# Graph layer's bias by TensorE, ELU joined from PSUM by two VectorE operations, and logits ahead of the transposes back

### What does this kernel compute?

```python
def _gcn_layer(x, W, b, edge_weight, edge_src, edge_dst):
    support = x @ W
    msgs = support[edge_src] * edge_weight[:, None]
    agg = jax.ops.segment_sum(msgs, edge_dst, num_segments=N_NODES)
    return agg + b
h = jax.nn.elu(_gcn_layer(x, W1, b1, edge_weight, edge_src, edge_dst))
h = jax.nn.elu(_gcn_layer(h, W2, b2, edge_weight, edge_src, edge_dst))
...
x = x + gnn(layernorm(x))
# feed-forward, on xf = layernorm(x)
H = jax.nn.gelu(xf @ W1 + b1, approximate=False)
probs = jax.nn.softmax(H @ Wg + bg, axis=-1)
assign = jnp.argmax(probs, axis=-1)
out = sum over e of where(assign == e, probs[:, e] * (H @ Wd[e] + bd[e]), 0)
x = x + out
```

### Which lines change?

The bias of a graph layer is no longer added by VectorE. TensorE adds it in PSUM with a product of a row of ones and the bias row ahead of the two Z products. VectorE then takes the positive part of `pZ` straight from PSUM; in layer 2 the same operation adds x. ScalarE reads `pZ` from PSUM for the negative part and writes the exponent to the other half of the same bank, from which VectorE joins the two. The separate maximum and the separate add of x are gone. The Z products now wait for the joined result (`s_elu`), not for the first VectorE operation (`s_zb`), since both halves of the ELU read `pZ`. The logits of the last two hidden tiles go to a free stretch of `pC` and are made before the two transposes back.

```diff
--- before.py
+++ after.py
@@ -245,7 +245,8 @@
         pG = pZ[0:NB, 0:P]
 
         pF = pC[:, :].rearrange("p (b n) -> p b n", b=2)[:, :, 0:PERB * PG].rearrange("p b (c g) -> p b c g", g=PG)
-        pLG = pZ[:, C + KC * W:C + KC * W + NX]
+        pLG = pC[:, 512 - NX:512]
+        pE = pZ[:, C:2 * C]
 
         def group_sum(u):
             at = u % 2 * C
@@ -304,7 +305,6 @@
         s_zneg = [sem(f"Z_negative_part_{l}") for l in range(2)]
         s_elu = [sem(f"elu_ready_{l}") for l in range(2)]
         s_free = [sem(f"elu_store_done_{l}") for l in range(2)]
-        s_eln = [sem(f"elu_step_{l}") for l in range(2)]
         s_h1st = sem("h1_stored")
         s_x1st = sem("x1_stored")
         s_xb = sem("x_block_loaded")
@@ -645,9 +645,9 @@
 
                 act.wait_ge(s_zb[layer], j + 2)
                 act.wait_ge(s_elu[layer], j + 1)
-                act.activation(zneg[:, :], zb[:, :], ACT.Relu, scale=-1.0).then_inc(s_zneg[layer], 1)
+                act.activation(zneg[:, :], pZ[:, 0:C], ACT.Relu, scale=-1.0).then_inc(s_zneg[layer], 1)
                 act.wait_ge(s_zneg[layer], j + 1)
-                act.activation(zexp[:, :], zneg[:, :], ACT.Exp, scale=-1.0).then_inc(s_zexp[layer], 1)
+                act.activation(pE, zneg[:, :], ACT.Exp, scale=-1.0).then_inc(s_zexp[layer], 1)
 
             def tick1(j, h):
                 if flows(0, j):
@@ -959,28 +959,29 @@
                 v.scalar_tensor_tensor(out=xnmr[:, :], in0=xmv[:, :, 0], scalar=-1.0, in1=xrstd[:, :],
                                        op0=ALU.mult, op1=ALU.mult).then_inc(s_xnmr, 1)
 
-            def z_biased(layer, j):
+            def z_positive(layer, j):
 
                 dve.wait_ge(s_z[layer], j + 1)
                 dve.wait_ge(s_zexp[layer], j + 1)
                 dve.wait_ge(s_elu[layer], j + 1)
-                v.tensor_tensor(zb[:, :], pZ[:, 0:C], brow[:, layer * C:(layer + 1) * C], ALU.add)\
-                 .then_inc(s_zb[layer], 1)
+                if layer == 0:
+                    v.tensor_scalar(zb[:, :], pZ[:, 0:C], 0.0, None, ALU.max).then_inc(s_zb[0], 1)
+                else:
+                    dve.wait_ge(s_xb, 16 * (j + 1))
+                    v.scalar_tensor_tensor(out=zb[:, :], in0=pZ[:, 0:C], scalar=0.0, in1=xb,
+                                           op0=ALU.max, op1=ALU.add).then_inc(s_zb[1], 1)
 
             def elu(layer, j, to):
 
-                dve.wait_ge(s_zneg[layer], j + 1)
-                v.tensor_scalar(zb[:, :], zb[:, :], 0.0, None, ALU.max).then_inc(s_eln[layer], 1)
-                if layer == 0:
-                    dve.wait_ge(s_free[0], j + 1)
-                dve.wait_ge(s_eln[layer], j + 1)
+                dve.wait_ge(s_free[layer], j + 1)
+                dve.wait_ge(s_zb[layer], j + 2)
                 dve.wait_ge(s_zexp[layer], j + 2)
-                return v.scalar_tensor_tensor(out=to, in0=zexp[:, :], scalar=-1.0, in1=zb[:, :],
-                                              op0=ALU.add, op1=ALU.add)
+                v.scalar_tensor_tensor(out=to, in0=pE, scalar=-1.0, in1=zb[:, :],
+                                       op0=ALU.add, op1=ALU.add).then_inc(s_elu[layer], 1)
 
             def tick1(j):
-                z_biased(0, j)
-                elu(0, j, hout).then_inc(s_elu[0], 1)
+                z_positive(0, j)
+                elu(0, j, hout)
 
             bc = Steps(dve, s_tick)
 
@@ -996,9 +997,9 @@
                                 lgpart[:, 1, :], ALU.add).then_inc(s_lg, 1)
 
             def tick2(j, between=None):
-                bc.base, bc.n = 3 * j, 0
+                bc.base, bc.n = 2 * j, 0
                 if flows(1, j):
-                    z_biased(1, j)
+                    z_positive(1, j)
                 logits_before(j)
                 if between:
                     between()
@@ -1013,8 +1014,6 @@
                     dve.wait_ge(s_gelu, j + 1)
                     v.tensor_tensor(hid, pB[:, :].rearrange("p (k n) -> p k n", k=KH),
                                     b1col[:, :].unsqueeze(2).to_broadcast([P, KH, P]), ALU.add).then_inc(s_hb, 1)
-                if flows(1, j):
-                    bc.then(elu(1, j, zb[:, :]))
                 if flows(2, j):
 
                     dve.wait_ge(s_std2, j + 2)
@@ -1023,10 +1022,8 @@
                     v.tensor_scalar(xn2, x1, bmv[:, 0:1], bstd[:, 1:2], ALU.subtract, ALU.mult).then_inc(s_xn2, 1)
                 if flows(1, j):
 
-                    dve.wait_ge(s_xb, 16 * (j + 1))
-                    dve.wait_ge(s_free[1], j + 1)
                     dve.wait_ge(s_xn2, j + 2)
-                    v.tensor_tensor(x1, zb[:, :], xb, ALU.add).then_inc(s_elu[1], 1)
+                    elu(1, j, x1)
                     dve.wait_ge(s_elu[1], j + 2)
                     bc.then(v.bn_stats(bstat[:, :], x1), own=True)
                     v.bn_aggr(bmv[:, :], bstat[:, :]).then_inc(s_var2, 1)
@@ -1396,9 +1393,10 @@
 
                 wg = (wg1, wg2)[layer]
                 pe.wait_ge(s_stage[layer], j + 2)
-                pe.wait_ge(s_zb[layer], j + 2)
+                pe.wait_ge(s_elu[layer], j + 2)
+                mm(pZ[:, 0:C], ones[0:1, :], brow[0:1, layer * C:(layer + 1) * C], start=True, stop=False)
                 for k in range(KC):
-                    last = mm(pZ[:, 0:C], stage[:, k, :], wg[:, k, :], start=(k == 0), stop=(k == KC - 1))
+                    last = mm(pZ[:, 0:C], stage[:, k, :], wg[:, k, :], start=False, stop=(k == KC - 1))
                 last.then_inc(s_z[layer], 1)
 
             def tick1(j):
@@ -1413,17 +1411,15 @@
                 for m in range(FUSED):
                     mm(pF[:, m // PERB, m % PERB, :], HT[:, m, :], identg[:, m, :], start=True, stop=True)
 
+                for m in range(FUSED, KH):
+                    last = mm(pLG, HT[:, m, :], identg[:, m, P:PG], start=(m == FUSED), stop=(m == KH - 1))
+                last.then_inc(s_log, 1)
                 if flows(3, j):
                     pe.wait_ge(s_xTc, j + 2)
                 for m in range(FUSED, KH):
                     at = C + (m - FUSED) * P
                     last = nc.tensor.transpose(pT[:, at:at + P], HT[:, m, :], ident[:, :])
                 last.then_inc(s_hback, 1)
-                if flows(1, j):
-                    pe.wait_ge(s_zb[1], j + 2)
-                for m in range(FUSED, KH):
-                    last = mm(pLG, HT[:, m, :], identg[:, m, P:PG], start=(m == FUSED), stop=(m == KH - 1))
-                last.then_inc(s_log, 1)
                 if flows(3, j):
 
                     pe.wait_ge(s_hb, j + 2)
```

### What does the profiler show before the change?

The page is one execution under the profiler, slowest core; times in us unless marked ns, Lnnn a source line. Parts: engine busy times, 40 slices in busy tenths (PEclk is TensorE's granted clock), DMA queues, the critical chain, the costliest instruction groups (busy, mean ns, idle before and its releaser), DMA issues.

```text
span 5618.5 us, 84378 instructions
## 1 busy us (share of the span) xinstructions
PE 3603.9 (64%) x21407; PEld 3294.0 (59%) x21408; DVE 2113.4 (38%) x7179; ACT 1217.8 (22%) x2041; POOL 3284.0 (58%) x3464
## 2 busy tenths in 40 slices
PE   4555544555555555557667667677677677669998
PEld 3554444454454444546666666666666666667777
DVE  6663323232223222324334433334333434354332
ACT  4551110000000000013223222222222222232111
POOL 5666556666666666555555565655555655524655
PEclk6666676666666666668777777777777777779999
DMA  4543333333333333223333333333333333335544
GB/s 152 167 153 95 89 91 95 93 95 95 94 97 95 93 95 97 88 79 103 106 112 113 111 115 107 115 111 110 111 110 106 115 107 115 104 114 166 161 154 136
DMA packets 248026, 626.78 MB, mean 112 GB/s; under 512 B 66279, under 2 KB 113014, under 8 KB 247358
## 3 DMA queue, kind: packets, MB, share of 16 engines
q0 software_dynamic: 173664, 491.88, 29.8%
q1 hardware_dynamic: 69646, 103.75, 5.1%
q10 hardware_dynamic: 4176, 26.61, 1.2%
HBM read 519.22 MB, written 103.73 MB: 111 GB/s over the span
## 4 chain that ended last, share of the span: by engine, by line
PE 44%; issue 30%; another core or an unknown queue 9%; DVE 8%; DVEq 5%; DMA 2%; ACT 2%; POOL 1%; ACTq 0%; POOLq 0%; SPq 0%
PE pA L1391 21%; PE pB L1432 14%; PE pZ L1401 3%; DVE S L864 3%; PE pC L1414 3%; DMA aggT<-pay_scratch,ids 2%; DVE LG L927 1%; DVEq L864 1%; PE pA L1544 1%; DVEq L890 1%; DVE aggT L915 1%; PE pZ L1425 1%; DVEq L915 1%; ACT rows L703 0%
## 5 line engine op out<-in xcount | busy, mean ns | idle before, releaser
L1391 PE MATMUL pA<-S,rows 128*128 128x96 f32 x12544 | 1842.0, 311 | 1002.1 <-issue 709.3
L1391 PEld LDWEIGHTS pA<-S,rows 128*128 128x128 f32 x12544 | 1789.1, 227 | 1073.6 <-issue 1065.6
L550 POOL DMA_INDIRECT rows<-h_scratch,idx x1564 | 1488.5, 952 | 1121.2 <-issue 424.2
L550 POOL DMA_INDIRECT rows<-xn_scratch,idx x1296 | 1227.4, 947 | 729.2 <-issue 363.1
L1432 PE MATMUL pB<-work,w 128*128 128x128 f32 x3232 | 794.1, 384 | 707.7 <-issue 700.4
L1432 PEld LDWEIGHTS pB<-work,w 128*128 128x128 f32 x3232 | 660.6, 282 | 835.6 <-issue 834.8
L864 DVE TENSOR_SCALAR S<-iota_p,tdst,twgt 128x96 f32<-128x96 f32 x3136 | 844.5, 351 | 267.1 <-issue 256.5
L915 DVE TENSOR_TENSOR aggT<-aggT,pA 128x192 f32 x784 | 278.3, 355 | 1367.5 <-remote 844.0
L967 DVE TENSOR_TENSOR zb<-pZ,brow 128x256 f32<-128x256 f32 x198 | 84.1, 425 | 1141.3 <-issue 697.7
L673 ACT ACTIVATE work<-pC 128x768 f32<-128x768 f32 x103 | 83.4, 810 | 1458.2 <-remote 1449.4
L1544 PE MATMUL pA<-aggT,work 128*128 x1680 | 386.9, 384 | 9.2 <-DVE work L1321 7.3
(11 more groups left out here) (200 smaller groups left out, 2603.4 us busy)
## 6 DMA issues: line engine op xcount, KB each, us to landing
pay_scratch<-work SPq DMA_DIRECT2D x98, 512.0 KB
rows<-h_scratch,idx POOLq DMA_INDIRECT x1564
rows<-xn_scratch,idx POOLq DMA_INDIRECT x1296
work<-in_x_dram ACTq DMA_DIRECT2D x15, 896.0 KB
xn_scratch<-work ACTq DMA_DIRECT2D x14, 896.0 KB
h_scratch<-work SPq DMA_DIRECT2D x98, 128.0 KB
pay_scratch<-work SPq DMA_DIRECT2D x98, 128.0 KB
work<-in_x_dram SPq DMA_DIRECT2D x97, 128.0 KB
```

What stands on the lines that cost most here:

```text
L550: pool.indirect_dma_start(rows[:, s, t, :], None, source, bass.IndirectOffsetOnAxis(at, 0))\
L1391: last = mm(to[:, k * W:(k + 1) * W], rows[:, slot, t, k * P:(k + 1) * P], Sx[:, t, :], start=(t == 0), stop=(t == T - 1))
```

### What were the times without the change?

| | us |
| --- | --- |
| median of 3 executions | 5640.34 |
| lowest and highest | 5606.52 and 5642.44 |
| the profiled execution | 5620.25 |
| its span | 5618.5 |
| TensorE matmul busy | 3603.9 (64%) |
| GpSimd busy | 3284.0 (58%) |
| VectorE busy | 2113.4 (38%) |
| ScalarE busy | 1217.8 (22%) |

### What was predicted before the run?

The prediction took TensorE's instruction stream to bound the kernel. Nearly 50 us for the second layer plus about 25 for the first, less some 30 for VectorE's waits and instructions, gave about +45 us: 5685 us, range 5590 to 5770 us.

### Faster or slower?

The kernel now needs 0.84% more time.

The changed kernel took 5671.13 us (median of 11 runs, 5654.37 to 5681.17) where the kernel before took 5627.06 us (11 runs, 5597.92 to 5647.64): ratio 1.0084, interval 1.0061 to 1.0106. By the ratio it is about 47 us slower; the two medians differ by 44 us. The profiled execution took 5679.21 us, with a span of 5677.5 us and a mean granted clock of 0.740.

A forecast was written before the change was run, and what follows sets the result against it.

The forecast's parts named there:

- TensorE leads where the change acts: Both layers: the path runs through TensorE's instruction stream; in the second layer VectorE sits idle 9.53 us awaiting group products.
- The product costs about 0.5 us a block in layer 2, 50 us: Second layer, ahead of each block's Z products: the bias product adds about 0.5 us in each of 98 steps, nearly 50 us.
- About 25 us in layer 1: First layer: the bias product is partly hidden behind TensorE's waits, so half the blocks are charged, about 25 us.
- VectorE's saved operations count almost nothing, some 30 us for waits and instructions where it does lead: VectorE's steps: about 0.7 us off each of 98 steps counts almost nothing; some 30 us is credited where VectorE leads.
- The new wait costs nothing: Z products awaiting the joined result: a second step is delayed about 1.3 us, but VectorE's matrices come later; nothing charged.
- The moved logits are well under 0.5 us: Logits made ahead of two transposes: the move changes well under 0.5 us a block.
- The way to the other side: VectorE's shorter step releases adds and matrices sooner: 69 us over 98 steps, about 5570 us; chance of over 1% faster 0.18.

### Why was the prediction right, and where its steps were not?

The time came out as forecast: 5671 us where 5685 was predicted, and 44 to 47 us more where 45 was. That it came so close was luck. Measured against a kernel that keeps all of VectorE's operations, the product costs 120 us where 75 was predicted, and VectorE's savings give back 80 us where 30 was: two terms of the sum were too small, and they cancelled.

**The main cause** is the bias product on TensorE. With that product alone added to the kernel before, the time went from 5611 to 5732 us, ratio 1.0206. With it alone taken out of the changed kernel, the time fell to 5610 us, ratio 0.9994. VectorE's fewer operations give back part of it: with all of them put back into the changed kernel, the ratio rose from 1.0084 to 1.0229.

- **"TensorE leads where the change acts."** Right for layer 2: in 2000 us of it no wait of TensorE that the profile lists was a wait for another engine, and with the product left out of layer 1 alone the ratio stayed at 1.0073.
- **"The product costs about 0.5 us a block in layer 2, 50 us."** Too small where VectorE keeps its operations: there the products of both layers cost 120 us (95 to 136). In the changed kernel the repeated times do not tell it from 50 us: the product in layer 2 alone takes the ratio from 0.9994 to 1.0073, 44 us (22 to 66). A single profile of each gives more, 2621 us against 2534 us without the product from the first add of layer 2 to the last, 87 us. In TensorE's stream of layer 2 a bias product takes 0.62 us (median of 98, from its first record to the first Z record) and a Z product 0.49 us (two of them 0.97 us), since the records overlap: more than the 0.5 us of the sum, less than the 0.95 us that two records add up to. A product with one row of weights is no cheaper than a full one. In the changed kernel's rows for the two source lines the columns are the shortest, median and longest duration in ns:

```profile
L1397 PEld LDWEIGHTS pZ<-brow,ones x392: 181/184/333, 450.0 to 5066.6; 1*128 1x128 f32 x196
L1397 PE MATMUL pZ<-brow,ones x392: 374/478/791, 450.0 to 5066.8; 1*128 1x256 f32 x196
...
L1399 PEld LDWEIGHTS pZ<-wg,stage x784: 186/190/338, 450.6 to 5067.7; 128*128 128x128 f32 x196
L1399 PE MATMUL pZ<-wg,stage x784: 379/483/796, 450.6 to 5067.9; 128*128 128x256 f32 x196
```

  The median is 478 ns against 483 ns. The Trainium skill, page "TensorE: Matmul & The Clock Gate", section "LDWEIGHTS (loading the stationary operand)", says that a weight load's time goes by its columns and not by its contraction rows; this trace agrees, with 184 ns for 1 row and 190 ns for 128 rows of 128 columns.
- **"About 25 us in layer 1."** Not shown. With the product left out there alone the ratio was 1.0073 (1.0038 to 1.0109) against 1.0084. The 17 halves with two steps were longer with the product, 27.96 us against 27.22 us, together 13 us, but the 63 halves with one step were shorter, 23.48 us against 23.76 us, so one profile of each does not settle it.
- **"VectorE's saved operations count almost nothing, some 30 us for waits and instructions where it does lead."** This is the step that failed. Without the product they are indeed worth nothing: the changed kernel without it took as long as the kernel before (0.9994). With the product they are worth 1.4%, about 80 us. The step took VectorE's idle 9.53 us ahead of an add as the reason why a shorter VectorE step cannot pay; the row names no engine for that wait ("remote"). Idle time did not tell: the same saving was worth nothing without the product and 80 us with it, and in 2000 us of layer 2 the profiles of these kernels list no wait of TensorE for VectorE.
- **"The new wait costs nothing."** Nearly: alone on the kernel before it took 1.0020 (1.0003 to 1.0036), about 11 us. The reason given, that VectorE's matrices come later anyway, does not hold in every half: in the one looked at in the changed kernel TensorE stood idle 18.31 us until the joined result was ready, and its next group products started right behind the Z products, at 548.71 us, while VectorE was building matrices until 549.45 us.
- **"The moved logits are well under 0.5 us."** Right: alone they gave 0.9990 (0.9972 to 1.0009).
- **The way to the other side, 5570 us with the product hidden.** Even with the product gone altogether the kernel took 5610 us, no faster than before. Without the product a shorter VectorE step had nothing to give.

**What stays open.** That VectorE's savings pay only beside the product is measured; how they do it is not shown. With all of VectorE's operations the first of the two halves of layer 2's loop body is 1.16 us longer than in the changed kernel (medians, 24.09 and 22.93), but its VectorE step is only 0.56 us longer (means of 5.02 and 4.46 us from the first logits operation to the step's end). In the second half the step is 0.5 us longer and the half only 0.1 us. TensorE's extra idle time has no wait for VectorE in it; it stands ahead of TensorE's own products under "issue", 630.5 us against 564.9 us in 2000 us of layer 2. From its first add to its last, layer 2 took 2679 us with all of VectorE's operations and 2621 us in the changed kernel, so in these two profiles it holds 58 of the 80 us; the rest was not placed. It may be the number of VectorE's instructions or their place in time that matters, and not the length of its step; no run told these apart. Of VectorE's two savings, the separate maximum, with its wait for ScalarE, seems to be the larger one: from the add of x apart to both apart the ratio went from 1.0103 to 1.0229, while the add of x apart alone moved it from 1.0084 to 1.0103, which is within the error. That kernel also turned the first operation from a maximum into a copy.

### What carries over to other kernels?

Moving a row's bias into the accumulation is not free where TensorE leads: price it as a product of the same columns, whatever the number of rows, and take the price from the distance between the starts of two products and not from the shortest record. Do not conclude from an engine's idle time that a saving on it is worthless, nor from a short gap behind its work that the saving will pay: here neither told. Two parts of one change can be worth nothing or a lot depending on each other, so test each both with and without the other.

### What did the hardware show that was not expected?

- The product of one row of ones, 256 columns, took 478 ns a record, as long as a product of 128 rows (483 ns).
- ScalarE's exponent took 388 ns into PSUM and 417 ns into SBUF, same shape and input (medians over 198 operations each, shortest and longest within 3 ns). The Trainium skill, page "ScalarE: Activation LUTs", section "Step-by-step: what each stage is for", states that ScalarE writes to PSUM with lower latency than to SBUF; these rows agree, by 29 ns. No run shows that it moved the time.

```profile
L650 ACT ACTIVATE zexp<-zneg x198: 416/417/419, 440.0 to 5014.8; 128x256 f32<-128x256 f32 x198
L650 ACT ACTIVATE pZ<-zneg x198: 387/388/389, 440.8 to 5069.2; 128x256 f32<-128x256 f32 x198
```

- The two halves of layer 2's loop body differ by 6 to 7 us, 22 to 24 us and 29 to 30 us, in every kernel measured, though both do the same work. The trace names most of VectorE's wait ahead of the next step in the longer one "issue". No run looked into it.
- Single profiles put the end of layer 1 up to 25 us apart for kernels that run the same operations there. The first add of layer 2 came at 2416.2 us before and at 2433.0 us with only layer 2's logits moved; it came at 2446.9 us in the changed kernel without the product and at 2422.3 us with the product in layer 2 alone. So differences of that size in one stage say nothing by themselves.
- In layer 2 both TensorE and VectorE pass stretches in which their instructions come one by one with "issue" before them. In the changed kernel TensorE stood idle 564.9 of 2000 us in this way, ahead of its hidden layer's products above all. All the idle time that the profile lists for TensorE there is of this kind, and no run looked into it.
